# Layernorm statistics fed straight from fp32, and a score buffer twice as deep in attention

**Profiler page.** How to read it: one execution, slowest core, us unless ns; L and a number is a source line. 1 busy time by engine, 2 the same in 40 slices (tenths; PEclk the granted TensorE clock), 3 DMA queues, 4 the chain that set the end, 5 groups by cost and what they waited for, 6 DMA issues and landing times.

```text
span 3649.7 us, 29068 instructions; the slowest of 8 cores (3608.9 to 3649.7 us)
## 1 busy us (share of the span) xinstructions
PE 2397.5 (66%) x8205; PEld 846.1 (23%) x8319; DVE 1254.3 (34%) x2561; ACT 1024.9 (28%) x2061; POOL 52.3 (1%) x78
## 2 busy tenths in 40 slices
PE   3798536873398536974774666666666666495697
PEld 0233102321043112331331111121111211141233
DVE  0202122032201222032125666666666666410203
ACT  3010331112310331102002554555545555403110
POOL 0000000000000000000000000000000000000000
PEclk9888557975598657985885555555555555596798
DMA  3421024302232024300310000000000000030332
GB/s 99 69 46 23 0 95 69 70 0 95 43 55 41 0 95 69 70 0 0 72 36 16 1 1 1 1 1 1 1 1 1 1 1 1 16 77 0 69 69 93
DMA packets 15267, 127.99 MB, mean 35 GB/s; under 512 B 6433, under 2 KB 6746, under 8 KB 7626
## 3 DMA queue, kind: packets, MB, share of 16 engines
q0 software_dynamic: 6864, 82.28, 12.5%
q1 hardware_dynamic: 8250, 43.83, 3.3%
HBM read 196.53 MB, written 9.27 MB: 56 GB/s over the span
## 4 chain that ended last, share of the span: by engine, by line
PE 52%; DVE 15%; ACT 14%; issue 11%; DMA 6%; DVEq 1%; ACTq 1%; POOL 0%; SPq 0%; POOLq 0%
PE bp_p L328 22%; PE PC L1477 5%; PE fe_p L583 4%; ACT ln_sq L187 4%; PE fe_p L525 4%; DVE madd L1404 4%; ACT madd L1396 3%; DVE xhat L252 3%; DMA x_res<-xall 3%; ACT probs L1432 3%; PE ln_sum L194 2%; PE PA L1312 2%; PE ln_sq L202 2%; PE ln_sum L197 2%; PE ln_sq L200 2%
## 5 line engine op out<-in xcount | busy, mean ns | idle before, releaser
L328 PE MATMUL bp_p<-xhat,wslotP 128*128 128x512 bf16 x2503 | 587.5, 394 | 64.2 <-DVE xhat L252 38.3
L1477 PE MATMUL PC<-qlat_h,kaug 65*128 65x512 bf16 (+3 forms) x768 | 340.6, 506 | 202.2 <-ACT probs L1432 192.6
L1456 PE MATMUL CV<-probs,vtT 128*65 128x512 bf16 (+3 forms) x768 | 345.8, 519 | 150.5 <-ACT probs L1432 150.5
L181 ACT ACTIVATE xhat<-x_res 128x1024 bf16<-128x1024 f32 x144 | 152.2, 1057 | 855.9 <-DVE x_res L593 318.4
L328 PEld LDWEIGHTS bp_p<-xhat,wslotP 128*128 128x128 bf16 x2560 | 250.8, 100 | 401.1 <-issue 178.4
L194 PE MATMUL ln_sum<-xhat,ones_bf 128*1 128x512 bf16 x144 | 83.2, 578 | 343.3 <-ACT ln_sq L187 343.3
L1404 DVE TENSOR_TENSOR madd<-madd,mr 128x256 f32<-128x256 f32 (+1 forms) x512 | 209.3, 409 | 264.2 <-ACT madd L1396 160.4
L368 ACT ACTIVATE bbuf<-bp_p,b_sb 128x1024 bf16<-128x1024 f32 x80 | 89.1, 1114 | 702.1 <-PE bp_p L341 702.1
L1396 ACT ACTIVATE madd<-PC 128x256 f32<-128x256 f32 (+1 forms) x512 | 185.5, 362 | 352.6 <-PE PC L1477 351.4
L1432 ACT ACTIVATE probs<-madd 128x256 bf16<-128x256 f32 (+1 forms) x512 | 206.7, 404 | 226.1 <-DVE madd L1404 220.3
L1382 DVE COPY_PREDICATED mr<-bandm_sb,ob 128x256 bf16<-128x256 uint8 (+1 forms) x512 | 210.6, 411 | 54.6 <-DVE ob L1368 2.3
(11 more groups left out here) (171 smaller groups left out, 2156.5 us busy)
## 6 DMA issues: line engine op xcount, KB each, us to landing
x_res<-xall SPq DMA_DIRECT2D x16, 2048.0 KB, 8.4
wslotP<-w1q POOLq DMA_DIRECT2D x16, 2048.0 KB, 16.7
wslotP<-varr POOLq DMA_DIRECT2D x4, 2048.0 KB, 15.5
wslotP<-uarr POOLq DMA_DIRECT2D x4, 2048.0 KB, 15.6
wslotP<-wqq POOLq DMA_DIRECT2D x4, 2048.0 KB, 14.9
wslotF<-woq POOLq DMA_DIRECT2D x4, 2048.0 KB, 14.6
wslotF<-w1q POOLq DMA_DIRECT2D x4, 2048.0 KB, 14.3
yout<-x_res SPq DMA_DIRECT2D x4, 2048.0 KB
```

The lines of the kernel that those rows point to most:

```text
L328: mi = t.matmul(P[par][:, 512 * half:512 * half + 512], lhsT, rhs_sb[:, NTOK * k + 512 * half: NTOK * k + 512 * half + 512], start=(k == 0 ...
L1456: mi = t.matmul(CV[0:65, a:b], vtT[:, 66 * j:66 * j + 65], probs[j % 2][:, a:b], start=(j == 0), stop=last)
L1477: mi = t.matmul(PC[:, a + dlt:b + dlt], kaug[0:65, 128 * i:128 * i + 128], ql[0:65, a:b], start=True, stop=True)
```

**Old kernel.**

| what | value |
|---|---|
| median of 3 runs | 3696.88 us (3626.96 to 3794.56) |
| the profiled execution's own time | 3651.33 us |
| its span on the slowest core | 3649.7 us |
| TensorE matmul (PE) busy | 2397.5 us, 66% |
| VectorE (DVE) busy | 1254.3 us, 34% |
| ScalarE (ACT) busy | 1024.9 us, 28% |
| mean granted TensorE clock, that core | 0.687 |
| ACT copy to xhat, L181, 144 times | 152.2 us |
| ACT square, L187, 144 times | 149.9 us |

**Task.**

```python
x = x + 0.5 * _L0_ffn_ref(_layernorm(x), U, V, W1, b1, W2, b2)
x = x + _L0_attn_ref(_layernorm(x), Wq, Wk, Wv, q_to_latent, v_up, Wo)
x = x + 0.5 * _L0_ffn_ref(_layernorm(x), U, V, W1, b1, W2, b2)

def _layernorm(x, eps=1e-5):
    m = mean(x); v = mean((x - m)**2)
    return (x - m) / sqrt(v + eps)

# attention: one latent key and one latent value for all heads
logits = einsum('bthl,bsl->bhts', q_latent, latent_k) * inv_sqrt_L
# causal mask; in the band 0 <= i-j <= 64 half of a second term is added
logits_recip = einsum('bthd,bsl->bhts', q_latent, latent_k) * inv_sqrt_L
attn = softmax(where(band, logits + 0.5 * logits_recip, logits))
ctx  = attn @ (latent_v @ v_up)
out  = ctx @ Wo.T
```

**Modification.** The bf16 copy is no longer made: the two matmuls that sum x read the fp32 chunk itself against an fp32 column of ones, ahead of the wait for the square. In attention, PC becomes four banks, so that even and odd key tiles have two each; PD is gone, and the epilogue's output product goes to the half of PA that its 1/sum is not in. The exponentials and score matmuls are cut at qlo + 512, where a bank ends.

```diff
--- before.py
+++ after.py
@@ -123,8 +123,7 @@
 
 
 def pc_delta(i):
-    qlo = qlo_of(i)
-    return (512 * (i % 2) - qlo) if NTOK - qlo <= 512 else 0
+    return 1024 * (i % 2) - qlo_of(i)
 
 
 def split_ranges(lo, hi, cuts):
@@ -167,7 +166,6 @@
         rstd = ps.enter_context(nc.sbuf_tensor(f"ln_r{u}", [1, NTOK], F32))
         sq_toks = []
         mm_toks = []
-        dst_free = bufs.pop('ln_dst_free', None)
         for c in range(NCH):
             par = c % 2
             @block.scalar
@@ -176,27 +174,20 @@
                     s.wait_ge(w0[c][0], w0[c][1])
                 if c >= 1:
                     s.wait_ge(ct.h, mm_toks[c - 1])
-                if dst_free is not None:
-                    s.wait_ge(dst_free[0], dst_free[1])
-                s.activation(dst[:, NTOK * c:NTOK * (c + 1)], src_chunks[c],
-                             AF.Copy).then_inc(cs.h, 1)
-                if w0[c] is not None:
-                    s.wait_ge(w0[c][0], w0[c][1])
-                if c >= 1:
-                    s.wait_ge(ct.h, mm_toks[c - 1])
                 s.activation(sq2[par][:, :], src_chunks[c],
                              AF.Square).then_inc(cs.h, 1)
-            cs.inc(1)
             sq_toks.append(cs.inc())
             @block.tensor
             def _(t, c=c, par=par):
+                if w0[c] is not None:
+                    t.wait_ge(w0[c][0], w0[c][1])
+                t.matmul(p_sum[:, 0:512], bufs['ones_f'][:, 0:1],
+                         src_chunks[c][:, 0:512],
+                         start=(c == 0), stop=(c == NCH - 1))
+                t.matmul(p_sum[:, 512:1024], bufs['ones_f'][:, 0:1],
+                         src_chunks[c][:, 512:1024],
+                         start=(c == 0), stop=(c == NCH - 1))
                 t.wait_ge(cs.h, sq_toks[c])
-                t.matmul(p_sum[:, 0:512], onesb[:, 0:1],
-                         dst[:, NTOK * c:NTOK * c + 512],
-                         start=(c == 0), stop=(c == NCH - 1))
-                t.matmul(p_sum[:, 512:1024], onesb[:, 0:1],
-                         dst[:, NTOK * c + 512:NTOK * (c + 1)],
-                         start=(c == 0), stop=(c == NCH - 1))
                 t.matmul(p_sq[:, 0:512], onesb[:, 0:1], sq2[par][:, 0:512],
                          start=(c == 0), stop=(c == NCH - 1))
                 t.matmul(p_sq[:, 512:1024], onesb[:, 0:1],
@@ -822,7 +813,6 @@
                     g.dma_start(out=vt512[:, :, 128 * j:128 * j + 128],
                                 in_=kv512[64:128, :, :]).then_inc(dlat.h, 16)
                 dlat.inc(32)
-                bufs['ln_dst_free'] = (ct.h, kv_tok)
 
             def qt_cb(m, pap, mm_tok):
                 @block.vector
@@ -1027,7 +1017,6 @@
             with contextlib.ExitStack() as ps2:
                 PA = ps2.enter_context(nc.psum_tensor("PA", [128, NTOK], F32))
                 CV = ps2.enter_context(nc.psum_tensor("CV", [128, NTOK], F32))
-                PC = ps2.enter_context(nc.psum_tensor("PC", [128, NTOK], F32))
                 @block.tensor
                 def _(t):
                     t.wait_ge(dlat.h, kst_tok)
@@ -1067,7 +1056,8 @@
                                 bufs['ones_bf'][:, 0:1])
                         mi.then_inc(cv.h, 1)
                     vtT_tok = cv.inc()
-                PD = ps2.enter_context(nc.psum_tensor("PD", [128, NTOK], F32))
+                PC = ps2.enter_context(
+                    nc.psum_tensor("PC", [128, 2 * NTOK], F32))
                 PF = {'pa': (cv.h, ksumT_cv), 'pb': (cv.h, 0),
                       'pc': (cv.h, 0), 'pdfree': 0, 'ctx_last': 0}
                 sco_last = {-2: 0, -1: 0}
@@ -1306,9 +1296,11 @@
                     nxt = A.get(h + 1)
                     ve_war = nxt['b8'] if nxt else 0
                     @block.tensor
-                    def _(t, rcp_tok=rcp_tok, ve_war=ve_war, lo=lo, hi=hi):
+                    def _(t, rcp_tok=rcp_tok, ve_war=ve_war, lo=lo, hi=hi,
+                          pdf=PF['pdfree']):
                         t.wait_ge(cs.h, rcp_tok)
                         t.wait_ge(cv.h, ve_war)
+                        t.wait_ge(cv.h, pdf)
                         t.matmul(PA[:, lo:hi], bufs['onesr_f'][:, :],
                                  rcp_row[:, lo:hi], start=True,
                                  stop=True).then_inc(ct.h, 1)
@@ -1322,26 +1314,29 @@
 
                 def emit_epi_out(h, half, rep, cvsb_tok, pd_free):
                     lo, hi = 512 * half, 512 * half + 512
+                    lo2 = 512 * (1 - half)
+                    nxt = A.get(h + 1)
+                    b8w = nxt['b8'] if (nxt and half == 0) else 0
                     @block.tensor
                     def _(t, h=h, cvsb_tok=cvsb_tok, pd_free=pd_free,
-                          lo=lo, hi=hi):
+                          lo=lo, hi=hi, lo2=lo2, b8w=b8w):
                         t.wait_ge(cv.h, cvsb_tok)
                         t.wait_ge(cv.h, pd_free)
-                        if h == 0 and lo == 0:
-                            t.wait_ge(cv.h, vtT_tok)
-                        t.matmul(PD[:, lo:hi],
+                        t.wait_ge(cv.h, b8w)
+                        t.matmul(PA[:, lo2:lo2 + 512],
                                  vup_sb[:, 128 * h:128 * h + 128],
                                  cv_sb[:, lo:hi], start=True,
                                  stop=True).then_inc(ct.h, 1)
                     ctx_tok = ct.inc()
                     PF['ctx_last'] = ctx_tok
                     @block.vector
-                    def _(v, h=h, rep=rep, ctx_tok=ctx_tok, lo=lo, hi=hi):
+                    def _(v, h=h, rep=rep, ctx_tok=ctx_tok, lo=lo, hi=hi,
+                          lo2=lo2):
                         v.wait_ge(cv.h, rep[1])
                         v.wait_ge(ct.h, ctx_tok)
                         v.tensor_mul(bbuf[:, NTOK * h + lo:NTOK * h + hi],
                                      rep_sb[:, lo:hi],
-                                     PD[:, lo:hi]).then_inc(cv.h, 1)
+                                     PA[:, lo2:lo2 + 512]).then_inc(cv.h, 1)
                     return cv.inc()
 
                 epi = {}
@@ -1418,7 +1413,7 @@
                                               (b - 1 + dlt) // 512 + 1):
                                 toks[bank] = tok
                         for (a, b) in split_ranges(qlo + lead, NTOK,
-                                                   (512,) if dlt == 0 else ()):
+                                                   (qlo + 512,)):
                             @block.scalar
                             def _(s, i=i, a=a, b=b, dlt=dlt):
                                 s.wait_ge(ct.h, sco_toks[i])
@@ -1465,8 +1460,8 @@
                                 dlt = pc_delta(i)
                                 for sem, val in fw:
                                     t.wait_ge(sem, val)
-                                pieces = (split_ranges(qlo, NTOK, (512,))
-                                          if dlt == 0 else [(qlo, NTOK)])
+                                pieces = split_ranges(qlo, NTOK,
+                                                      (qlo + 512,))
                                 for (a, b) in pieces:
                                     bank = (a + dlt) // 512
                                     for back in (1, 2):
@@ -1491,7 +1486,7 @@
                                                PF['pdfree'])
                             PF['pdfree'] = co1
                             PF['pb'] = (cv.h, s1[0])
-                            PF['pa'] = (cv.h, r1[1])
+                            PF['pa'] = (cv.h, co1)
                         if h + 1 < H and 2 <= i <= 15:
                             emit_A_stage(h + 1, i - 2)
                         if i == 22:
@@ -1507,14 +1502,16 @@
                         if i < NT:
                             emit_outer(i)
                             emit_select(i)
-                        fw = [(dsy.h, st['r64']), PF['pc']] if i == 0 else []
+                        fw = ([(dsy.h, st['r64']), PF['pc']]
+                              + ([(cv.h, vtT_tok)] if h == 0 else [])
+                              ) if i == 0 else []
                         emit_iter(i, fw)
                         if i < NT:
                             emit_madd(i)
                             emit_exp(i)
                     sco_last[h] = sco_toks[NT - 1]
-                    PF['pc'] = (cs.h, max(exp_toks[NT - 2][0],
-                                          exp_toks[NT - 1][1]))
+                    PF['pc'] = (cs.h, max(*exp_toks[NT - 2].values(),
+                                          *exp_toks[NT - 1].values()))
                     if h + 1 < H:
                         epi['pend'] = (h, sc_toks[NT - 1])
                     else:
```

**Outcome.** Run time went down by 9.5%.

| | before | after |
|---|---|---|
| median of 10 runs | 3687.52 us (3625.80 to 3794.56) | 3340.88 us (3279.49 to 3487.72) |
| profiled execution | 3651.33 us | 3282.62 us |
| ratio after / before | | 0.9047, 95% interval 0.9031 to 0.9062 |

The account below looks back on a forecast made before the run. Bounds: ScalarE and TensorE taking turns in the statistics loops, and attention's score matmuls waiting for exponentials. 3650 - 255 - 120 = 3275 us, plus a little for late loads and throttling: 3300 us, range 3190 to 3480.

Parts of the forecast that it names:

- The loops: Nine layernorm statistics loops: without the copy, at full clock, about 2.15 us a chunk instead of 4.11; -255 us in all.
- the warming: Statistics loops: a few microseconds at the low clock before TensorE speeds up, included in each loop's fall from 66 to about 37 us.
- Attention: Key tiles 0 to 15: doubled PC makes only tile i-2 count, VectorE sets 2.15 us instead of 2.64; -120 us over 16 heads.
- the tiles around it: Attention tiles around the next head's preparation: a period below 2.15 us, within the 7 to 8 us gained a head.
- The base: Whole kernel before the change: 3650 us, taken from the profiled execution, from which the gains were subtracted.
- the 25 us that I added for late loads and denser work: Whole kernel: a little added to the 3275 us sum for chunks waiting for their load and throttling of denser work.
- The other side: Loops stay at 1.2 GHz, 4.4 us a chunk (+40 us), shared PA eats attention's gain: near 3690 us; within 2% 0.06, slower 0.02.

**Why the prediction was right, and where it was wrong.**

**Main cause.** The kernel is 346 us faster (3627 to 3281 us) mainly because ScalarE and TensorE no longer take turns in the nine layernorm statistics loops. A chunk took 4.11 us, two ScalarE operations and then four matmuls; it takes 2.15 us, with the square beside the sum matmuls. With the loop changed and attention left alone the kernel took 3349 us, 278 us less. With only the order put back, so that the sum matmuls wait for the square again, it took 3488 us, and a chunk 3.60 us. With both ScalarE operations and the bf16 matmuls put back but not the turns, it took 3251 us, and a chunk 1.89 us: the copy that the change removed is no loss to keep once nothing waits for it. The fp32 way to this overlap leans on the clock as well: at the low level the four matmuls of a chunk need 2 x 1.71 + 2 x 0.43 = 4.28 us, and the first two squares of the first loop still start 4.19 us apart; only the rise to the high level made it 2.15.

**The loops, forecast 255 us, measured 278.** The forecast was that each of the nine loops falls from 66 to about 37 us, which is 261 us and not 255. The mechanism was right: fp32 matmuls four times as long, with the square hidden beside them, at a clock that rises because TensorE has no gaps. The trace shows 1.71 us for an fp32 matmul of 512 columns at first and 0.86 us later in the same loop. The term was a little small because I charged every loop with the warming. The later loops start at the high clock at once, with TensorE dense before them: in the second loop, behind the FFN, the first matmul on squares comes at 323.09 us and the next chunk's at 325.24, 2.15 us apart from the start. The Trainium skill, "TensorE: Matmul & The Clock Gate", section "Back-to-back issue gap", gives N / 1.2 ns at the low clock and N / 2.4 + 2.5 ns at the high one for what it calls the isolated gap, 427 and 216 ns for 512 columns; the trace agrees, with 0.43 us before and 0.215 after. Its 131 ns for a sustained stream at 512 columns is not met: 22 matmuls in a row at 2971.64 us took 4.91 us, 0.216 us each from start to start. The Trainium skill, "FP8 and Floating Point Precision", section "TensorE Precision Notes", counts four passes for true fp32; the trace agrees, with 0.86 against 0.215 us.

**Attention, forecast 120 us, measured 71 alone (346 - 278 = 68 in the whole).** The pace beside the preparation of the next head was forecast as 2.15 us a key tile, set by VectorE, and is 2.0 to 2.2 between tiles 7 and 13, from 2.45 to 2.63. The step that failed is the word that the tiles around it would gain as well, which made 7 to 8 us a head; a head fell from 75.8 to 72.4 us, the mean of the second to the fifteenth. The first head gained 5.1 us, and the last fell from 70.1 to 56.8 us between its first and last scores. Two things were missed.

First, key tiles 0 to 4 gained nothing: their score matmuls start 7.6, 3.1, 3.2, 2.8 and 3.9 us apart before, and 7.7, 3.2, 3.4, 2.8 and 3.9 after. TensorE takes its work in program order, and other work stands there between the score matmuls. Between tiles 0 and 1, 7.7 us, it is the epilogue of the head before: TensorE waits 4.18 us for the reciprocal of ScalarE. Between the later ones it is the preparation of the next head. Timeline after the change, the epilogue's matmul at 1991.04 us, then scores of tile 4 at 2002.90 and of tile 5 at 2006.84 us:

```profile
1991.04 2.04 PE L1304 MATMUL PA<-rcp_row,onesr_f 1*128 1x512 f32 x2 [4.18 <-ACT rcp_row L1289]
...
2002.67 1.00 ACT L1142 ACTIVATE cfin<-PA 1x1024 f32<-1x1024 f32 x1
2002.90 0.95 PE L1472 MATMUL PC<-qlat_h,kaug 65*128 65x512 bf16 x2
...
2003.76 1.15 ACT L1145 ACTIVATE cb_sb<-cfin,hlk 1x1024 f32<-1x1024 f32 x1
...
2005.05 0.58 PE L1162 MATMUL PA<-qsh_bf,onesr_bf 1*128 1x512 bf16 x1 [1.20 <-ACT cb_sb L1145]
...
2006.84 0.95 PE L1472 MATMUL PC<-qlat_h,kaug 65*128 65x512 bf16 x2
```

The preparation's matmul at 2005.05 us waits for a logarithm and an exponential of ScalarE, 2.15 us in a row, and tile 5's scores stand behind it. How many banks PC has does not matter to either. The last head has no next head to prepare, and from tile 1 on it gains at once. Tiles 1 and 5:

```profile
2788.93 1.04 PE L1472 MATMUL PC<-qlat_h,kaug 65*128 65x512 bf16 x2
...
2796.49 0.95 PE L1472 MATMUL PC<-qlat_h,kaug 65*128 65x512 bf16 x2
```

and the same tiles in the kernel before:

```profile
3110.70 1.04 PE L1477 MATMUL PC<-qlat_h,kaug 65*128 65x512 bf16 x2
...
3121.92 0.90 PE L1477 MATMUL PC<-qlat_h,kaug 65*128 65x384 bf16 x2 [0.88 <-ACT probs L1432]
```

Its tiles 1 to 5 take (2796.49 - 2788.93) / 4 = 1.89 us each, where the kernel before took (3121.92 - 3110.70) / 4 = 2.80 us. Its tiles 0 and 1 are 7.7 us apart all the same, so that gap is not the preparation's. What holds tiles 0 to 4 is read from these traces; no run moved the epilogue or the early steps of the preparation.

Second, the faster tiles come sooner to the wait for a transfer. The row of maxima goes to DRAM and back, and VectorE stands for it in program order: 32.3 us in all of attention after the change, 8.8 before. With the step that uses the row taken four tiles later the kernel took 3255 us, 26 us less. From the start of tile 5 to that of tile 15 a head had gained 5.1 us (25.4 to 20.3); from there to tile 17 it gave 1.7 back (4.9 to 6.6).

**The total, forecast 3300 us.** The base was 23 us too high: the 3650 us came from the profiled execution, in which cores 6 and 7 alone ran the first FFN at a granted clock of 0.81, where core 0 had 0.98; from the first layernorm to the second core 6 needed 355.5 us and core 0 327.7. The loops gave 23 us more than forecast, attention 52 less, and the 25 us that I added for late loads and denser work were not needed. 3627 - 278 - 68 = 3281. That the total came within 20 us is in part luck: three errors to one side (23, 23 and 25 us) and one of 52 us to the other nearly cancel.

**The other side.** I had named cold fp32 matmuls as the way to end near 3690 us. They did not stay cold, not even with the square put ahead of them, where TensorE stood for 1.30 of every 3.60 us; and with 3488 us that kernel was still faster than the one before.

**What to carry to other kernels.**

Before an operation is taken away because it is on the path, ask what makes it serial: here a wait that let one square buffer be written only after the last reader, and one order of instructions. The turns cost more than the operation, and breaking them by a second buffer gave more than removing the copy. When a stage is sped up, list the in-order waits of every engine in the same stretch, DMA round trips above all: they come due earlier, and here VectorE's wait for one grew from 8.8 to 32.3 us.

**What the hardware showed that was not expected.**

- TensorE kept the high clock through a loop in which it was busy for 29.08 of 45.00 us, with a gap of 1.30 us in every chunk (matmuls 0.215 us apart); that is with the square put back ahead of all four matmuls. In the ninth loop of that kernel, after a wait of 2.68 us, it fell to 0.43 us for about a chunk and came back. The loop before the change had gaps of 2.24 us in 4.11, and its matmuls were 0.43 us apart. Right behind an FFN at the high clock its first chunk still had them 0.215 apart (382.08 and 382.30 us); from the second chunk on (385.35 us) they were slow again.
- With both ScalarE operations put back but overlapped, TensorE was busy for 15.19 of 24.00 us in the first loop, and its matmuls went back and forth: 0.215 us apart from 31.07, 0.43 from 34.48, 0.215 from 37.67, 0.43 from 44.41, 0.215 from 47.98 us. ScalarE's pace of 1.89 us a chunk was the same at both.
- In the first loop before the change the granted clock is shown as 1.00 while the matmuls are 0.43 us apart, which is 1.2 GHz. The spacing of the matmuls tells the level there, not the column.
- Attention kept a granted clock of 0.50 after the change too, although it takes 1172 us and not 1237 for the same matmuls. The clock gave nothing there.
